# Roots, Newton step, k's rotation and two copies reordered in a pipelined local-attention block

## What was changed

- In stage 1 ScalarE takes the roots of the first two tiles ahead of its cast of `h2T` and of the first four exponentials, and VectorE makes their Newton step ahead of `projected` and of q's rotation.
- VectorE's bound and scaling of the sums is a `scalar_tensor_tensor` with a tile of constants in place of a `tensor_scalar` with two constants.
- In stage 1 the copy of `oT` goes from ScalarE to VectorE, behind the reciprocal. In stage 2 the copy of `kT` goes from ScalarE to VectorE.
- In stage 2 VectorE rotates k first, before `gated(1)`; it waits for the product and not for ScalarE's square, and ScalarE's square waits for the rotation.
- In the odd stages GpSimd's addition for k stands in front of the scaling; in the even ones it stays behind.
- TensorE's products for q and k also wait for the squares of the tile before.

```diff
--- before.py
+++ after.py
@@ -45,7 +45,7 @@
 PAIR_OPS = 4
 SS_SCALE = float(2 ** 18)
 FIRST, TABLES, HIDDEN, LATE = 2, 2, 2, 3
-ZEROS, SETS = 9, 2 + 7 * DEPTH
+ZEROS, SETS = 10, 2 + 7 * DEPTH
 EARLY_SETS = 2 + 6
 AH, ADH, AF = 16, 8, 512
 AFC = AF // P
@@ -218,6 +218,7 @@
         tmpA = sb("tmpA", [P, 3, SEQS * TILES])
         mvA = sb("mvA", [P, SEQS * TILES, 2])
         tiny = sb("tiny", [P, TILES])
+        scales = sb("scales", [P, 4 * HEADS])
         aden = sb("aden", [P, TILES, AH])
 
         nA = sq[:, N:2 * N].rearrange("p (t d) -> p t d", t=TILES)
@@ -783,8 +784,10 @@
                         if s == 0:
                             pe.wait_ge(hT_done, unit + 1)
                         wait(pe, t_ready[1], 2 * gA)
+                        wait(pe, sq_done[1], gA)
                         product(1, k_ready)
                         wait(pe, t_ready[0], 2 * gA)
+                        wait(pe, sq_done[0], gA)
                         product(0, q_ready)
                     if s == 3 and not last:
                         if U1:
@@ -998,13 +1001,16 @@
                     if U0:
                         act.wait_ge(k_ready, gA + 1)
                         wait(act, ss_done, gA)
+                        if s == 2:
+                            act.wait_ge(t_ready[1], 2 * gA + 2)
                         nc.scalar.activation(sq[:, INNER:2 * INNER], bK, ACT.Square).then_inc(sq_done[1], 1)
                         act.wait_ge(q_ready, gA + 1)
                         nc.scalar.activation(sq[:, 0:INNER], bQ, ACT.Square).then_inc(sq_done[0], 1)
                     if qs:
-                        act.wait_ge(kT_ready, gS_ + 1)
-                        nc.scalar.copy(kT[:, :, WINDOW + ts * P:WINDOW + (ts + 1) * P],
-                                       bT[1].rearrange("p (b c) -> p b c", b=PAIRS)).then_inc(kT_evac, 1)
+                        if s != 2:
+                            act.wait_ge(kT_ready, gS_ + 1)
+                            nc.scalar.copy(kT[:, :, WINDOW + ts * P:WINDOW + (ts + 1) * P],
+                                           bT[1].rearrange("p (b c) -> p b c", b=PAIRS)).then_inc(kT_evac, 1)
                         act.wait_ge(qT_ready, gS_ + 1)
                         nc.scalar.copy(qT[:, :, :], bT[0].rearrange("p (b c) -> p b c", b=PAIRS)).then_inc(qT_evac, 1)
                     if s == 2 and U2 and drain < 0:
@@ -1030,13 +1036,13 @@
                         for n in range(TILES):
                             nc.scalar.activation(hn[:, n, :], h2[:, n, :], ACT.Identity, bias=shift[:, n:n + 1],
                                                  scale=rstd[:, n:n + 1]).then_inc(hn_ready, 1)
+                    if s == 1 and U0:
+                        roots(0)
                     if s == 1 and U2:
                         act.wait_ge(h2T_ready, unit - 1)
                         nc.scalar.copy(h2T_hi[:, :], bV).then_inc(h2T_evac, 1)
                     if qs:
                         exponentials(0)
-                    if s == 1 and U0:
-                        roots(0)
                     if s == 3 and drain == 0:
 
                         act.wait_ge(x1_done, g0)
@@ -1050,7 +1056,7 @@
                     if s == 1 and U2 and drain < 0:
                         nc.scalar.preload_act_table_set("gelu_and_others")
                         gelu(1, bM, 2)
-                    if pw:
+                    if pw and not (s == 1 and U0):
                         act.wait_ge(o_ready, gP + 1)
                         nc.scalar.copy(oT[:, :, :], bT[0].rearrange("p (b c) -> p b c", b=PAIRS)).then_inc(oT_evac, 1)
                     if s == 1 and U2 and drain < 0:
@@ -1142,7 +1148,10 @@
                     def turned(n):
 
                         bank = (bQ, bK)[n]
-                        dve.wait_ge(sq_done[n], gA + 1)
+                        if s == 2 and n == 1:
+                            dve.wait_ge(k_ready, gA + 1)
+                        else:
+                            dve.wait_ge(sq_done[n], gA + 1)
                         wait(dve, added[n], gA)
                         cosines = ropeL[:, layer, s, 0, n, :].rearrange("p a d -> p (a d)")
                         nc.vector.tensor_tensor(t1[:, n, :, :], bank.rearrange("p (h d) -> p h d", h=HEADS),
@@ -1158,7 +1167,7 @@
                     def bounded_sums():
 
                         dve.wait_ge(ss_done, gA + 1)
-                        nc.vector.tensor_scalar(x, x, 1e-24, SS_SCALE, ALU.max, ALU.mult).then_inc(norm_step, 1)
+                        nc.vector.scalar_tensor_tensor(x, x, 1e-24, scales[:, :], ALU.max, ALU.mult).then_inc(norm_step, 1)
 
                     def inverse_norms():
 
@@ -1179,12 +1188,20 @@
                         dve.wait_ge(wo_ready, gP)
                         nc.vector.tensor_tensor(yt(i - 1, s), bM[:, 0:D], yt(i - 1, s), ALU.add).then_inc(x1_done, 1)
 
+                    if s == 2 and U0:
+                        turned(1)
+                    if s == 2 and U0:
+                        ts = (s - 2) % TILES
+                        dve.wait_ge(kT_ready, gS_ + 1)
+                        nc.vector.tensor_copy(kT[:, :, WINDOW + ts * P:WINDOW + (ts + 1) * P],
+                                              bT[1].rearrange("p (b c) -> p b c", b=PAIRS)).then_inc(kT_evac, 1)
                     if s == 2 and U2 and drain < 0:
                         gated(1, bM, 3, 1)
                     if s == 3 and U2 and drain < 0:
                         gated(2, bV, 6, 3)
                     if U0:
-                        turned(1)
+                        if s != 2:
+                            turned(1)
                         dve.wait_ge(sq_done[0], gA + 1)
                         nc.vector.tensor_reduce(ss[:, pair, (s % 2) * 2 * HEADS:(s % 2 + 1) * 2 * HEADS],
                                                 sq[:, :].rearrange("p (h d) -> p h d", h=2 * HEADS), AX.X, ALU.add).then_inc(ss_done, 1)
@@ -1203,6 +1220,8 @@
 
                         dve.wait_ge(h2T_evac, unit - 1)
                         nc.vector.tensor_tensor(h2T_lo[:, :], bV, h2T_hi[:, :].bitcast(F32), ALU.subtract).then_inc(h2T_done, 1)
+                    if s == 1 and U0:
+                        inverse_norms()
                     if s == 1 and U1 and U2:
                         projected()
                     if s == 3 and U0:
@@ -1238,12 +1257,13 @@
                         gated(0, bK, 2, 1)
                         gated(1, bS[1], 4, 2)
                         gated(2, bT[1], 6, 3)
-                    if s == 1 and U0:
-                        inverse_norms()
                     if qs:
                         dve.wait_ge(exp_done, 2 * gS_ + 2)
                         wait(dve, pn_done, 2 * gS_)
                         nc.vector.reciprocal(rs[:, :], sums[:, :]).then_inc(rs_ready, 1)
+                    if s == 1 and pw and U0:
+                        dve.wait_ge(o_ready, gP + 1)
+                        nc.vector.tensor_copy(oT[:, :, :], bT[0].rearrange("p (b c) -> p b c", b=PAIRS)).then_inc(oT_evac, 1)
                     if s < 2 and drain == 0:
                         residuals(dve, f, s, s + 1)
                     if isinstance(i, int) and i < 2:
@@ -1313,6 +1333,7 @@
             nc.vector.memset(epsilon[:, :], 1e-5).then_inc(zeros_set, 1)
             nc.vector.memset(minus_one[:, :], -1.0).then_inc(zeros_set, 1)
             nc.vector.memset(tiny[:, :], 1e-6).then_inc(zeros_set, 1)
+            nc.vector.memset(scales[:, :], SS_SCALE).then_inc(zeros_set, 1)
 
             first_norm(0)
             dve.wait_ge(first_in, 16 * FIRST)
@@ -1348,6 +1369,8 @@
                         nc.gpsimd.tensor_tensor(rot[:, s, n, :], t1[:, n, :, :].rearrange("p h d -> p (h d)"), rot[:, s, n, :],
                                                 ALU.add).then_inc(added[n], 1)
 
+                    if U0 and s % 2:
+                        add(1)
                     if sc:
 
                         pool.wait_ge(norm_step, PAIR_OPS * (2 * unit + (0, 1, 1, 2)[s]))
@@ -1356,7 +1379,7 @@
                         both = rot[:, tn, :, :].rearrange("p n (h d) -> p (n h) d", h=HEADS)
                         nc.gpsimd.tensor_tensor(both, both, rn[:, tn // 2, (tn % 2) * 2 * HEADS:(tn % 2 + 1) * 2 * HEADS]
                                                 .unsqueeze(2).to_broadcast([P, 2 * HEADS, DH]), ALU.mult).then_inc(rot_ready, 1)
-                    if U0:
+                    if U0 and s % 2 == 0:
                         add(1)
                     if s == 0 and U2:
```

## What the kernel has to compute

```python
x = x + 0.5 * _L0_ffn_ref(_layernorm(x), ...)     # two layers, 8 heads of 64
x = x + _L0_attn_ref(_layernorm(x), ...)
x = x + 0.5 * _L0_ffn_ref(_layernorm(x), ...)
...
def _layer(x, wqkv, qs, ksc, wo, lg, lb, w1, b1, w2, b2):
    qkv = shift_token(x) @ wqkv
    q, k, v = ...                                 # to heads
    q = l2norm(q) * qs                            # t / clip(norm(t), 1e-12)
    k = l2norm(k) * ksc
    q, k = rotary_xpos(q, k)
    o = local_attention(q, k, v)                  # window 64, looks one window back
    x = x + o @ wo
    h = layernorm(shift_token(x)) @ w1 + b1
    a, g = jnp.split(h, 2, axis=-1)
    x = x + (a * gelu(g)) @ w2 + b2
```

## Where the time went without the edit

| | |
|---|---|
| Time, median of 3 runs | 1555.14 us (1553.92 to 1557.78) |
| Profiled execution: its own time / span | 1556.52 us / 1554.7 us |
| TensorE busy, matmul | 1376.0 us (89%) |
| ScalarE busy | 1158.7 us (75%) |
| VectorE busy | 1105.5 us (71%) |
| GpSimd busy | 986.8 us (63%) |
| Granted TensorE clock, mean | 0.974 |

### One profiled run, no edit

The page is one execution under the profiler, slowest core; times in us unless marked ns, Lnnn a source line. Parts: engine busy times, 40 slices in busy tenths (PEclk is TensorE's granted clock), DMA queues, the critical chain, the costliest instruction groups (busy, mean ns, idle before and its releaser), DMA issues. The chain is left out here.

```text
span 1554.7 us, 43007 instructions
## 1 busy us (share of the span) xinstructions
PE 1376.0 (89%) x15320; PEld 1124.0 (72%) x15320; DVE 1105.5 (71%) x2362; ACT 1158.7 (75%) x3590; POOL 986.8 (63%) x899
## 2 busy tenths in 40 slices
PE   3679999999999999985879779999999999999985
PEld 2558777777777777774857567777777777787774
DVE  6857777777777777766745567777777777777763
ACT  2588888888888888862445588888888888888872
POOL 2566777777777777752102467777777777777772
PEclk9799999999999999997999899999999999999998
DMA  5011111111111111100000111111111111111111
GB/s 209 21 32 29 37 34 37 37 37 37 37 38 38 37 37 37 31 18 5 1 1 1 31 32 39 38 37 37 36 31 37 37 38 38 37 37 37 31 22 61
DMA packets 89687, 56.39 MB, mean 36 GB/s; under 512 B 72720, under 2 KB 72848, under 8 KB 89488
## 3 DMA queue, kind: packets, MB, share of 16 engines
q1 hardware_dynamic: 88410, 55.16, 15.4%
q10 hardware_dynamic: 1206, 0.29, 0.1%
HBM read 7.21 MB, written 2.10 MB: 6 GB/s over the span
## 5 line engine op out<-in xcount | busy, mean ns | idle before, releaser
L1357 POOL TENSOR_TENSOR rot<-rot,rn 128x1024 f32<-128x1024 f32 x128 | 243.5, 1902 | 290.7 <-DVE rn L1170 284.0
L994 ACT ACTIVATE pr<-ps,nmax 128x128 f32<-128x128 f32 x1024 | 360.8, 378 | 14.5 <-DVE nmax L1195 14.5
L1348 POOL TENSOR_TENSOR rot<-t,rot 128x512 f32<-128x512 f32 x256 | 327.6, 1280 | 16.6 <-DVE rot L1151 16.6
L1375 POOL TENSOR_TENSOR pr<-pr,rs 128x512 f32<-128x512 f32 x256 | 261.6, 1043 | 63.9 <-DVE rs L1246 63.9
L1148 DVE TENSOR_TENSOR t<-ps,ropeL 128x512 f32<-128x512 f32 x256 | 175.3, 685 | 101.2 <-ACT sq L1001 86.4
L994 ACT ACTIVATION_READ_ACCUMULATOR pr<-ps,nmax 128x1 f32 x1024 | 223.6, 218 | 0.0
L752 PE MATMUL ps<-wqkv_hi,hT_hi 128*128 (+1 forms) x384 | 176.0, 458 | 27.3 <-DVE rot L1151 13.6
L1195 DVE TENSOR_REDUCE nmax<-ps 128x8 f32<-128x1024 f32 x128 | 156.5, 1223 | 40.4 <-PE ps L832 37.1
L1151 DVE TENSOR_TENSOR rot<-ps,ropeL 128x512 f32<-128x512 f32 x256 | 174.2, 680 | 0.0
L759 PE MATMUL ps<-ids,rot 128*128 128x128 f32 x1024 | 143.4, 279 | 33.5 <-POOL rot L1357 32.3
L759 PEld LDWEIGHTS ps<-ids,rot 128*128 128x128 f32 x1024 | 120.6, 143 | 62.1 <-POOL rot L1357 47.2
(11 more groups left out here) (172 smaller groups left out, 3042.6 us busy)
## 6 DMA issues: line engine op xcount, KB each, us to landing
Vm<-Vs SPq DMA_DIRECT2D x224, 128.0 KB, 2.3
yst<-Y SPq DMA_DIRECT2D x32, 128.0 KB
h<-Y SPq DMA_DIRECT2D x30, 128.0 KB
yst<-Y SPq DMA_DIRECT2D x32, 112.0 KB
h<-Y SPq DMA_DIRECT2D x32, 112.0 KB
out<-X SPq DMA_DIRECT2D x8, 256.0 KB, 2.0
Y<-in_wqkv SPq DMA_DIRECT2D x2, 768.0 KB, 7.1
X<-in_x SPq DMA_DIRECT2D x1, 1536.0 KB, 6.8
```

The costliest lines, as they stand in the source:

```text
L994: e = nc.scalar.activation(pr[:, ts % 2, b, :], bS[h][:, pair * P:(pair + 1) * P], ACT.Exp, bias=nmax[:, 4 * h + pair:4 * h + pair + 1], a ...
L1348: nc.gpsimd.tensor_tensor(rot[:, s, n, :], t1[:, n, :, :].rearrange("p h d -> p (h d)"), rot[:, s, n, :], ALU.add).then_inc(added[n], 1)
L1357: nc.gpsimd.tensor_tensor(both, both, rn[:, tn // 2, (tn % 2) * 2 * HEADS:(tn % 2 + 1) * 2 * HEADS] .unsqueeze(2).to_broadcast([P, 2 * HEA ...
L1375: nc.gpsimd.tensor_tensor(p4, p4, rs[:, 4 * b:4 * b + 4].unsqueeze(2).to_broadcast([P, 4, P]), ALU.mult).then_inc(pn_done, 1)
```

## Timing with the edit

Run time went down by 1.3%.

The changed kernel takes 1533.61 us in the median of four runs (1532.45 to 1536.06). Against the kernel before, timed beside it (1554.53 us), the ratio is 0.9866 with a 95% interval of 0.985 to 0.9882: faster by 1.3%, about 21 us. The profiled execution has a span of 1530.7 us, against 1554.7 us; its mean granted TensorE clock is 0.975, against 0.974, so the clock does not explain the gain.

The account below looks back on a forecast made before the run. Bound: a chain passing between engines, with TensorE nearly full around it. Net about 0.85 us a unit, 24 us in 28 units plus 1 us in the rest: 1555 - 25 = 1530 us, range 1515 to 1547 us.

Parts of the forecast that it names:

- the roots: Stage 1, ScalarE: moved into 1.62 us of idle time before h2T's cast, they bring the first gelu about 0.5 us forward.
- limit: The gain stops at the hidden product, which needs the first gelu and moves from 334.38 to about 333.55.
- the bounding operation: VectorE's 32 columns beside GpSimd's addition: 1.21 us falls to about 0.2 us, bringing pT's copies 0.9 us forward.
- TensorE's wait for pT: TensorE's 0.62 us wait ends as pT's copies come earlier; h2T_lo leaves about 0.35 us of that.
- the wait for the scaled tile: TensorE's transposes wait 0.95 us once a unit for GpSimd's scaling; an earlier Newton step saves up to that.
- the two copies: Taken off ScalarE's queue they free 1.2 us, so squares, qT and the second gelu keep up.
- The other side: VectorE becomes late in stage 2, costing TensorE 0.3 us in each of 32 units: 10 us, giving 1565 us; slower 0.06.

## Review

### Why the prediction was right, and where it was not

**The main cause.** The change is faster because ScalarE's two root operations left the chain that sets the time in stages 1 and 2: cast of h2T (the transposed MLP input), eight exponentials, load of the gelu table, first gelu, and TensorE's hidden product, the first MLP product that needs this gelu. That also ended the wait of the transposes for the scaled tile, the rotated tile that GpSimd has scaled by the inverse norms. A unit's length is read here as the distance of two of ScalarE's gelu table loads, of which each unit has one; a profile has 26 such lengths. Put into the old kernel alone, the roots and the Newton step ahead take 12.6 us off the 26 lengths, where the whole change takes 15.1 us off. With these lines back in the old place and all the rest of the change kept, the 26 lengths take 1040.2 us, as in the kernel before (1040.3 us), and the kernel 1549.3 us against the changed one's 1533.6 us. Roots and Newton step were always moved together; how the gain parts between the shorter chain and the earlier tile is read from traces below.

**Right: direction, place and limit.** The prediction said that the roots would fit into ScalarE's idle time before the cast, that the transposes' wait of 0.95 us would go, and that the gain would then stop at the first gelu, for which the hidden product has to wait. All three are in the trace: the cast's idle time fell from 1.62 to 0.75 us; GpSimd's scaling started 2.29 us behind the cast's start instead of 3.79 us (forecast 1.9 us), and the wait is gone; TensorE's next hidden product now finds the gelu late by 0.38 us in the queue of its weight loads:

```profile
326.94 0.19 PEld L740 LDWEIGHTS ps<-h2T_hi,w_hi 128*128 128x128 f32 x1 [0.38 <-ACT gS L976]
```

The time forecast, 1530 us, was 3.6 us under the measured 1533.6 us. But it was reached with a unit's gain that was too large (0.85 us, in 28 units 24 us; measured 0.59 us in the first layer and 0.53 us in the second, 15.1 us in 26 lengths) and with only 1 us for everything outside those units, where the two profiled executions differ by 8.9 us. That these two misses nearly cancel is luck.

**Wrong step: the bounding operation.** The prediction had VectorE's bounding and scaling of the sums fall from 1.21 to about 0.2 us by its new form. In the first layer it took 1.22 us in stage 1, and in stage 3 it went from 0.18 us to 1.31 us. Form is not what matters; it matters whether a GpSimd operation has started first. In the kernel before, GpSimd's addition starts first in stage 1 of the first layer (325.62 against 325.72 us), and VectorE's 32 columns end 0.04 us after it (326.93 and 326.89 us):

```profile
325.62 1.27 POOL L1348 TENSOR_TENSOR rot<-t,rot 128x512 f32<-128x512 f32 x1
```

In the second layer VectorE is first and takes 0.18 us, with the addition beside it hardly longer:

```profile
565.79 0.18 DVE L1161 TENSOR_SCALAR ss<-ss 128x32 f32<-128x32 f32 x1
565.81 1.29 POOL L1348 TENSOR_TENSOR rot<-t,rot 128x512 f32<-128x512 f32 x1
```

When GpSimd's additions were held until the bounding operation was done, the new form took 0.19 us as well. The change also moves k's addition in stage 3 ahead of the scaling, right behind q's, which is what now covers the bounding operation there in the first layer (in the second it took 0.19 to 0.20 us):

```profile
338.48 2.51 POOL L1369 TENSOR_TENSOR rot<-t,rot 128x512 f32<-128x512 f32 x2
...
339.73 1.31 DVE L1170 SCALAR_TENSOR_TENSOR ss<-ss,scales 128x32 f32<-128x32 f32 x1
```

The Trainium skill states on its page "SBUF — State Buffer", section "Who interferes with whom", that VectorE shares one pair of SBUF ports with GpSimd, that an operation of VectorE takes it either in a two-port mode, which `tensor_scalar` can enter, or with two SBUF inputs against a GpSimd operation that reads SBUF, and that "Whoever issues first gets the shared pair for the whole instruction". The change swaps one of these two cases for the other, and VectorE's times agree with the rule: 1.2 to 1.3 us behind GpSimd, 0.18 us ahead of it. Where the two records start within 0.01 us of each other, their order does not tell who was first: in the changed kernel VectorE took 1.33 us in a unit where its record starts 0.01 us ahead of the addition's.

**Wrong step: TensorE's wait for pT as a gain.** The prediction counted about 0.35 us from ending TensorE's 0.62 us wait for pT (the transposed attention weights, copied by VectorE behind the bounding operation) among what the transposes could save, though it then let the gelu cap the sum. The wait did not end, and its end would have brought nothing: with GpSimd's additions held it was gone, TensorE waited for h2T_lo (the low part of h2T) and for the gelu instead, and a unit took 39.54 us against 39.51 us. In the changed kernel's second layer the wait stood in five of ten units and was absent from the other five, at 39.30 to 39.34 us a unit either way. TensorE was 89% busy in the profile, so each of its waits looked like time; from the cast to the first gelu ScalarE sets the time.

**Mis-sized: the roots.** They were taken for about 0.5 us of ScalarE; their durations are 0.25 and 0.23 us. From the start of the cast of h2T to that of the table load it was 3.78 us before and is 3.41 us now, so they stood in the way for 0.37 us. Operations on ScalarE overlap in the records; an added copy with a duration of 0.34 us moved its follower by 0.17 us, and 0.18 us was what a unit lost by it. The forecast moved the hidden product by 0.83 us, 0.50 us by the earlier gelu and 0.33 us by the wait in front of it; measured were 0.37 and 0.34 us, and not all of the second reached the unit.

**Mis-sized: the wait for the scaled tile.** It was 0.95 us in the old trace, in both layers. In the first layer the hidden product behind it started 2.38 us after the start of the table load (334.38 - 332.00) and now starts 2.04 us after it, so only 0.34 us of the wait had reached it. Further on still less is left. ScalarE's copy of pT in stage 2 came 8.19 us after the table load,

```profile
332.00 1.28 ACT L1051 ACT_TABLE_LOAD   x1
...
334.38 0.48 PE L739 MATMUL ps<-h2T_hi,w_hi 128*128 128x512 f32 x1
...
340.19 0.58 ACT L1026 COPY pT<-ps 128x512 f32<-128x512 f32 x1 [0.48 <-PE ps L766]
```

7.99 us after it with the roots and the Newton step ahead alone, and 7.86 to 7.89 us in the changed kernel. In the second layer the same wait stood in the old trace,

```profile
571.87 1.90 POOL L1357 TENSOR_TENSOR rot<-rot,rn 128x1024 f32<-128x1024 f32 x1 [4.77 <-DVE rn L1170]
...
572.18 1.28 ACT L1051 ACT_TABLE_LOAD   x1
...
573.83 0.66 PE L759 MATMUL ps<-ids,rot 128*128 128x128 f32 x4 [0.95 <-POOL rot L1357]
...
574.24 0.48 PE L739 MATMUL ps<-h2T_hi,w_hi 128*128 128x512 f32 x1
```

and cost nothing: the hidden product already started 2.06 us after the table load, and the copy of pT 8.00 us after it.

What parts the two layers is the bounding operation. VectorE does it in the same stage ahead of the Newton step; in the old kernel it took 1.21 us in the first layer, and GpSimd's scaling started 0.01 us behind the table load, whereas in the second it took 0.18 us and the scaling started 0.31 us ahead of the load. With the roots in the old place and the rest of the change kept, one unit of the second layer had a bounding operation of 0.19 us: its hidden product started 2.04 us after the table load and the next load came after 39.74 us, where units with 1.33 us had 2.26 us and 39.90 to 39.94 us. The stretch from the cast to the table load was 3.78 or 3.79 us in all of them, so the difference arises behind the load. By these traces the slow bounding operation did cost about 0.2 us a unit in the old order, by way of the late scaled tile and not of the wait for pT; with the Newton step ahead it costs nothing. No run was made for this alone.

So the roots and the Newton step ahead are worth 0.37 us + 0.20 us a unit in the first layer (measured alone: 40.10 - 39.53 = 0.57 us) and 0.38 us in the second (39.83 - 39.45).

**Not priced in the prediction.** It took the two copies for 1.2 us of ScalarE (in the trace each moved its follower by 0.46 us) and gave them no gain of their own. The copies on VectorE bring 0.15 us a unit in the first layer and 0.22 us in the second, as measured by putting them back on ScalarE. The new waits for the squares in TensorE's queue cost 0.10 us a unit in the first layer and nothing in the second: with one of the eight in a unit kept, a unit took 39.41 and 39.32 us, against 39.51 and 39.30 us. These parts do not simply add up: without the roots all of them together left a unit at 40.12 and 39.86 us.

**The other side.** The prediction feared VectorE, with more work in stage 2, as the late engine there. It got 57 us more work over the span (1105.5 to 1162.2 us) and did not become late: its first gated product in stage 2 had waited 3.26 us before and still waits 0.37 us for TensorE.

**Open.** Of the 24.0 us between the two spans, 8.9 us lie outside the steady units: 4.3 us before the first gelu table load, 3.0 us around the block between the two calls, the rest at the end. The first of these points came at 124.98 to 131.65 us in the eight kernels profiled, at 124.98 us in the one with an operation more than the changed kernel, which had 127.33 us. Outside the 26 lengths the eight profiles spent 502.7 to 514.4 us, the kernel before the most, and its profiled execution was 2 us above its median. The kernel with only the roots and the Newton step put back spent 507.1 us there, and its median was 0.3% below the kernel before although its units were as long. The single runs of the kernel before reach from 1549.65 to 1560.58 us. So part of the 8.9 us is scatter; how much was not separated.

### What to carry to other kernels

A visible wait on the busiest engine is worth only what the next waits behind it leave: follow the chain on to the first operation that two paths must both reach (here the hidden product behind the gelu), and take the smaller of the two gains. A wait that shows need not be the one that costs: a slow operation can hurt through another path, as the bounding operation did through the scaled tile. Measure short operations by how far they move their follower, not by their duration. And read a small change in the distance of an operation that comes once in each repetition; here the two calls of one execution agreed within 0.05 us a unit, where the single runs of one kernel differed by several microseconds.

### What the runs showed of the hardware

- A VectorE operation on 128x32 values in SBUF took 0.18 to 0.20 us when it started ahead of a GpSimd addition and 1.2 to 1.3 us when the addition had started just before it; it then ended 0.03 to 0.05 us after that addition. The addition took 1.27 or 1.28 us when it was first, and 1.29 to 1.31 us when VectorE's short operation was first. `tensor_scalar` with constants and `scalar_tensor_tensor` with a second SBUF tile behaved alike. VectorE's reductions and rotations beside GpSimd's work kept their durations (1.21 and 0.68 us).
- Seven more semaphore waits in TensorE's queue, each of them already implied by the wait before it, cost 0.10 us a unit in one layer's loop and nothing in the other's.
- A table load of ScalarE took 1.28 us and the gelu started 0.01 us after its end (324.91 + 1.28 = 326.19, and 326.20). The Trainium skill's page "ScalarE: Activation LUTs", section "What ACT_TABLE_LOAD costs", states about 1283 ns for the load, and the trace agrees with that; the further 1380 ns of draining that the section adds to a switch did not show here: only 0.11 us lay between the end of the last exponential (324.39 + 0.41 us) and the load, and the measured figure stands.
